# Layer norms of the last two runs turned by 32x32 squares and a DRAM round trip, in halves

### What is the reference?

```python
def _ln(x):
    mu = jnp.mean(x, axis=-1, keepdims=True)
    var = jnp.mean(jnp.square(x - mu), axis=-1, keepdims=True)
    return (x - mu) * jax.lax.rsqrt(var + 1e-6)

# x (8, 256, 256), cond (8, 256), ada_w (256, 6 * 256), ssm_w1 and ssm_w2 (256, 256),
# ff_w1 (256, 512), ff_w2 (512, 256); all float32
emb = jnp.dot(jax.nn.silu(cond), ada_w) + ada_b
shift_msa, scale_msa, gate_msa, shift_mlp, scale_mlp, gate_mlp = jnp.split(emb, 6, axis=-1)
norm = _ln(x) * (1.0 + scale_msa[:, None]) + shift_msa[:, None]
h = jax.nn.gelu(jnp.dot(norm, ssm_w1) + ssm_b1, approximate=False)
x = x + gate_msa[:, None] * (jnp.dot(h, ssm_w2) + ssm_b2)
norm2 = _ln(x) * (1.0 + scale_mlp[:, None]) + shift_mlp[:, None]
hf = jax.nn.gelu(jnp.dot(norm2, ff_w1) + ff_b1, approximate=True)
return x + gate_mlp[:, None] * (jnp.dot(hf, ff_w2) + ff_b2)
```

### Which lines change?

Run 6 is turned by squares as well as run 7. The squares are formed from every eighth feature instead of from 32 neighbours, so that each half (one sequence of the group) goes out in one store of 2 KB per partition and comes back in one load of 512-byte pieces, into a layout in which layer 2's features lie even in one chunk and odd in the other. TensorE's transposes of runs 4 and 5 and of the modulation's rows read every second column to agree with that, and the rows of `ff_w1` are laid out so on the host. Both turns are put ahead of the stores of results in the sync engine's list. ScalarE's and VectorE's lists are rearranged around them: ScalarE splits run 6's norm between two gelus of run 5 and normalises run 7 after run 5's last split of h. TensorE's list loses the transposes of run 6. With `TURNED` at 6, `tile_cols` takes every second column of `h` for the down product of run 6 too.

```diff
@@ -48,8 +48,9 @@
 
     BY_HALVES = 2
 
-    TURNED = 7
+    TURNED = 6
     SQ = 32
+    BLOCKS = P // SQ
 
     SLOT = 32
     SLOTS = P // SLOT
@@ -67,8 +68,9 @@
 
         xres = sb("xres", [P, NG, TILES, D])
         xhat = sb("xhat", [P, 2, TILES, D])
-        squares = sb("squares", [P, D // SQ, HALVES, SQ, CT])
-        turned = sb("turned", [P, KD, GT])
+
+        squares = sb("squares", [P, HALVES, D // SQ, SQ, CT])
+        turned = sb("turned", [P, HALVES, BLOCKS, KD, SQ * CT])
         stats = sb("stats", [P, RUNS, TILES, 6])
         meanvar = sb("meanvar", [P, RUNS, TILES, 2])
         vareps = sb("vareps", [P, RUNS, TILES])
@@ -166,8 +168,8 @@
         xhat_ready = [sem(f"xhat_ready{i}") for i in range(RUNS)]
         transposed = sem("transposed")
         squares_ready = sem("squares_ready")
-        squares_stored = [sem(f"squares_stored{i}") for i in range(TURNED, RUNS)]
-        turned_loaded = [sem(f"turned_loaded{i}") for i in range(TURNED, RUNS)]
+        squares_stored = [[sem(f"squares_stored{i}_{hb}") for hb in range(HALVES)] for i in range(TURNED, RUNS)]
+        turned_loaded = [[sem(f"turned_loaded{i}_{hb}") for hb in range(HALVES)] for i in range(TURNED, RUNS)]
         norm_hi_ready = sem("norm_hi_ready")
         norm_lo_ready = sem("norm_lo_ready")
         up_done = sem("up_done")
@@ -225,11 +227,15 @@
 
             if i < TURNED:
                 return ps_tr[hb][:, k, :]
-            return turned[:, k, :].rearrange("q (p e) -> q p e", p=P // SQ)[:, :, CT * SQ * hb:CT * SQ * (hb + 1)]
+            return turned[:, hb, :, k, :]
 
         def by_squares(i, cols):
 
-            return cols if i < TURNED else cols.rearrange("q (p e) -> q p e", p=P // SQ)
+            return cols if i < TURNED else cols.rearrange("q (p e) -> q p e", p=BLOCKS)
+
+        def features(n, k):
+
+            return slice(P * k, P * (k + 1)) if n == 0 else slice(k, D, KD)
 
         def tile_cols(i, t, hidden):
 
@@ -296,16 +302,18 @@
 
             def turn(i):
 
-                rows = xhat_scratch[i - TURNED].rearrange("(c q) (p e) -> p q c e", q=SQ, p=P // SQ)
-                sp.wait_ge(squares_ready, TILES * (i - TURNED + 1))
-                for p in range(P // SQ):
-                    sp.dma_start(rows[p], squares[SQ * p:SQ * (p + 1), :, :, :, :].rearrange("q c h j t -> q c (h j t)")
-                                 ).then_inc(squares_stored[i - TURNED], 16)
-                if i > TURNED:
+                n = i - TURNED
+                for hb in range(HALVES):
+                    sp.wait_ge(squares_ready, TILES * n + CT * (hb + 1))
+                    sp.dma_start(xhat_scratch[n, hb], squares[:, hb, :, :, :].rearrange("p c j t -> p (c j t)")
+                                 ).then_inc(squares_stored[n][hb], 16)
+                if n > 0:
                     sp.wait_ge(norm_lo_ready, norm_count(i - 1, HALVES - 1))
-                sp.wait_ge(squares_stored[i - TURNED], 16 * (P // SQ))
-                sp.dma_start(turned[:, :, :], xhat_scratch[i - TURNED].rearrange("(k q) t -> q k t", q=P)
-                             ).then_inc(turned_loaded[i - TURNED], 16)
+                for hb in range(HALVES):
+                    sp.wait_ge(squares_stored[n][hb], 16)
+                    sp.dma_start(turned[:, hb, :, :, :].rearrange("r p k e -> r p (k e)"),
+                                 xhat_scratch[n, hb].rearrange("(p q) (c e) -> p (q c e)", q=SQ, e=SQ * CT)
+                                 .rearrange("p (r e) -> r p e", r=P)).then_inc(turned_loaded[n][hb], 16)
 
             def store(i, hb):
                 b = HALVES * group_of(i) + hb
@@ -314,10 +322,9 @@
                              xres[:, group_of(i), tile_span(hb), :].rearrange("p c f -> p (c f)")
                              ).then_inc(out_stored, 16)
 
-            store(4, 0)
+            turn(6)
             turn(7)
-            store(4, 1)
-            for i in range(5, LAST):
+            for i in range(NG, LAST):
                 for hb in range(HALVES):
                     store(i, hb)
             for t in range(TILES):
@@ -346,11 +353,11 @@
             def split_norm(i):
                 if i > 1:
                     act.wait_ge(up_done, chunk(i - 2, M[layer_of(i - 2)] - 1))
-                if i >= TURNED:
-                    act.wait_ge(turned_loaded[i - TURNED], 16)
                 for hb in range(HALVES):
                     if i < TURNED:
                         act.wait_ge(transposed, half_count(i, hb))
+                    else:
+                        act.wait_ge(turned_loaded[i - TURNED][hb], 16)
                     for k in range(KD):
                         act.activation(by_squares(i, norm_hi[:, i % 2, k, cols_of(hb)]), features_of(i, hb, k),
                                        ACT.Identity, scale=scale[:, k, half_count(i, hb) - 1:half_count(i, hb)]
@@ -431,9 +438,12 @@
             normalise(6)
 
             hidden_pair(5, 0)
+            gelu(5, 2)
             split_norm(6)
+            gelu(5, 3)
+            split_h(5, 2)
+            split_h(5, 3)
             normalise(7)
-            hidden_pair(5, 2)
 
             hidden_pair(6, 0)
             split_norm(7)
@@ -479,11 +489,11 @@
                         ALU.mult, ALU.subtract).then_inc(norm_lo_ready, 1)
 
             def turn_squares(i):
-                if i > TURNED:
-                    dve.wait_ge(squares_stored[i - 1 - TURNED], 16 * (P // SQ))
                 for t in range(TILES):
+                    if i > TURNED and t % CT == 0:
+                        dve.wait_ge(squares_stored[i - 1 - TURNED][t // CT], 16)
                     dve.wait_ge(xhat_ready[i], t + 1)
-                    dve.transpose(squares[:, :, t // CT, :, t % CT], xhat[:, i % 2, t, :].rearrange("p (c j) -> p c j", j=SQ)
+                    dve.transpose(squares[:, t // CT, :, :, t % CT], xhat[:, i % 2, t, :].rearrange("p (j c) -> p c j", j=SQ)
                                   ).then_inc(squares_ready, 1)
 
             def split_h(i, m):
@@ -607,17 +617,18 @@
             apply_gate(3, 1)
             split_h(4, 3)
 
+            turn_squares(6)
             ln_stats(7, whole)
             split_h(5, 0)
             split_h(5, 1)
             apply_gate(4, 0)
             split_norm(6, 0)
             split_norm(6, 1)
-            turn_squares(7)
             split_h(5, 2)
             split_h(5, 3)
 
             apply_gate(4, 1)
+            turn_squares(7)
             split_h(6, 0)
             split_h(6, 1)
             apply_gate(5, 0)
@@ -751,7 +762,7 @@
                     pe.wait_ge(xhat_ready[i], t + 1)
                     for k in range(KD):
                         mm = pe.transpose(ps_tr[hb][:, k, P * c:P * (c + 1)],
-                                          xhat[:, i % 2, t, P * k:P * (k + 1)], ident[:, :])
+                                          xhat[:, i % 2, t, features(layer_of(i), k)], ident[:, :])
                 mm.then_inc(transposed, 1)
 
             def up(i, m):
@@ -833,7 +844,7 @@
             def modulation_columns():
                 pe.wait_ge(gates_ready, 1)
                 for k in range(KD):
-                    mm = pe.transpose(ps_cols[:, P * k:P * (k + 1)], gate_rows[:, 0, P * k:P * (k + 1)], ident[:, :])
+                    mm = pe.transpose(ps_cols[:, P * k:P * (k + 1)], gate_rows[:, 0, features(1, k)], ident[:, :])
                 mm.then_inc(columns_ready, 1)
 
             def shift_product():
@@ -930,8 +941,6 @@
             pe.wait_ge(w_down_hi_ready[1], 1)
             pe.wait_ge(w_down_lo_ready[1], 1)
             down(4, 0)
-            transpose_xhat(6, 0)
-            transpose_xhat(6, 1)
             up(5, 2)
             up(5, 3)
             down(4, 1)
@@ -978,7 +987,7 @@
         "w1": chunks_inside(inputs["L0_cond_ssm_w1"]),
         "w2": chunks_inside(inputs["L0_cond_ssm_w2"]),
         "down_biases": _np.stack([inputs["L0_cond_ssm_b2"], inputs["L0_cond_ff_b2"]]),
-        "ff_w1": chunks_inside(inputs["L0_cond_ff_w1"]),
+        "ff_w1": _np.asarray(inputs["L0_cond_ff_w1"]).reshape(P, KD, -1),
         "ff_w2": chunks_inside(inputs["L0_cond_ff_w2"]),
     }
 
```

More of the change, by code:

```diff
@@ L991 @@
     args.append(nc.dram_tensor("gate_scratch", (2, B, 2, D), _mybir.dt.float32, kind="Internal").ap())
-    args.append(nc.dram_tensor("xhat_scratch", (1, D, 2 * x.shape[1]), _mybir.dt.float32, kind="Internal").ap())
+    args.append(nc.dram_tensor("xhat_scratch", (2, 2, P, x.shape[1] * D // P), _mybir.dt.float32, kind="Internal").ap())
     args.append(nc.dram_tensor("out_0_dram", arrays["in_x_dram"].shape, _mybir.dt.float32, kind="ExternalOutput").ap())
```

### What did one profiled run look like?

One profiled execution on the slowest core, in us unless ns is written; L12 is line 12 of the kernel. 1 busy time (PEld: TensorE's weight loads), 2 busy tenths in 40 slices (PEclk: granted clock), 3 DMA queues, 4 the chain that ended last, 5 costly groups with the idle time before them and its releaser, 6 DMA issues.

```text
span 92.2 us, 1738 instructions
## 1 busy us (share of the span) xinstructions
PE 85.6 (93%) x576; PEld 74.9 (81%) x576; DVE 59.8 (65%) x165; ACT 63.2 (69%) x142; POOL 60.2 (65%) x74
## 2 busy tenths in 40 slices
PE   5999999969999999959999999999999999999960
PEld 3788795668889689649898998988989888999950
DVE  1489988294985992795795679944624555524560
ACT  2766788993997989936999997977408979400000
POOL 3066865396967699997999949999970039254100
PEclk9999999999999999999999999999999999999997
DMA  2999999229999920000000000019283003003422
GB/s 42 341 370 389 400 300 232 82 52 261 418 411 420 412 89 7 0 0 4 0 0 0 0 7 0 0 62 252 60 277 145 7 0 114 0 0 114 169 95 78
DMA packets 6925, 12.92 MB, mean 140 GB/s; under 512 B 822, under 2 KB 2550, under 8 KB 6918
## 3 DMA queue, kind: packets, MB, share of 16 engines
q1 hardware_dynamic: 6630, 12.55, 39.5%
q10 hardware_dynamic: 288, 0.28, 1.0%
HBM read 10.18 MB, written 2.65 MB: 139 GB/s over the span
## 4 chain that ended last, share of the span: by engine, by line
PE 56%; DMA 10%; DVE 9%; SPq 7%; POOL 6%; issue 6%; ACT 1%; POOLq 0%; ACTq 0%
DMA w_up<-in_ff_w_dram 10%; PE ps_down L803 8%; PE ps_up L770 8%; PE ps_down L805 8%; PE ps_down L804 8%; PE ps_up L766 7%; PE ps_up L765 7%; POOL xres L697 4%; DVE norm_lo L475 3%; SPq L249 3%; PE ps_tr L753 3%; SPq L245 2%; DVE stats L455 2%; DVE h_lo L491 1%; SPq L256 1%
## 5 line engine op out<-in xcount | busy, mean ns | idle before, releaser
L697 POOL TENSOR_TENSOR xres<-xres,branch 128x512 f32<-128x512 f32 x14 | 17.9, 1294 | 11.4 <-DVE branch L501 11.4
L803 PE MATMUL ps_down<-w_down_hi,h_hi 128*128 128x256 f32 x80 | 23.0, 288 | 1.0 <-DVE h_lo L491 1.0
L805 PE MATMUL ps_down<-w_down_hi,h_lo 128*128 128x256 f32 x80 | 22.6, 283 | 0.0
L804 PE MATMUL ps_down<-w_down_lo,h_hi 128*128 128x256 f32 x80 | 22.6, 283 | 0.0
L491 DVE TENSOR_TENSOR h_lo<-ps_up,h_hi 128x512 fp32r<-128x512 f32 x24 | 15.5, 683 | 8.1 <-ACT h_hi L372 8.1
L690 POOL TENSOR_TENSOR xres<-xres,gate 128x512 f32<-128x512 f32 x16 | 20.5, 1303 | 0.1
L365 ACT ACTIVATE ps_up<-ps_up,up_bias 128x256 f32<-128x256 f32 x48 | 19.0, 462 | 1.9 <-PE ps_up L770 1.9
L455 DVE BATCH_NORM_STATS2 stats<-xres 128x6 f32<-128x256 f32 x32 | 11.8, 416 | 9.1 <-POOL xres L697 6.5
L765 PE MATMUL ps_up<-norm_hi,w_up_lo 128*128 128x512 f32 x44 | 17.7, 402 | 0.0
L342 ACT ACTIVATE xhat<-xres,mean_rstd,rstd 128x256 f32<-128x256 f32 x28 | 14.8, 618 | 3.8 <-POOL mean_rstd L670 3.7
L766 PE MATMUL ps_up<-norm_hi,w_up_hi 128*128 128x512 f32 x44 | 17.3, 392 | 0.0
(11 more groups left out here) (77 smaller groups left out, 108.2 us busy)
## 6 DMA issues: line engine op xcount, KB each, us to landing
gate<-gate_scratch SPq DMA_DIRECT2D x8, 512.0 KB, 7.9
xres<-in_x_dram SPq DMA_DIRECT2D x8, 256.0 KB, 5.0
out_dram<-xres SPq DMA_DIRECT2D x6, 256.0 KB, 2.0
ada_sb<-in_ada_w_dram SPq DMA_DIRECT2D x5, 256.0 KB, 5.9
w_up<-in_ff_w_dram SPq DMA_DIRECT2D x1, 512.0 KB, 9.6
w_down<-in_ff_w_dram SPq DMA_DIRECT2D x1, 512.0 KB, 6.0
xhat_scratch<-squares SPq DMA_DIRECT2D x4, 128.0 KB, 2.4
turned<-xhat_scratch SPq DMA_DIRECT2D x1, 512.0 KB, 4.1
```

Of the source, the lines that this page charges most:

```text
L697: pool.tensor_tensor(dst, dst, branch[:, i % 2, hb, :, :], ALU.add).then_inc(residual_done, 1)
L803: pe.matmul(dst, tile_cols(i, t, h_hi[:, i % 2, m, :]), w_down_hi[n][:, m, :], start=(m == 0), stop=False)
L804: pe.matmul(dst, tile_cols(i, t, h_hi[:, i % 2, m, :]), w_down_lo[n][:, m, :], start=False, stop=False)
L805: mm = pe.matmul(dst, tile_cols(i, t, h_lo[:, i % 2, m, :]), w_down_hi[n][:, m, :], start=False, stop=(m == M[n] - 1))
```

### What were the times without the change?

| | |
|---|---|
| time, median of 3 runs | 94.33 us (93.97 to 95.52) |
| the profiled execution's own time | 94.24 us |
| its span | 92.2 us |
| TensorE matmul busy | 85.6 us (93%), 576 instructions |
| VectorE busy | 59.8 us (65%) |
| ScalarE busy | 63.2 us (69%) |
| GpSimd busy | 60.2 us (65%) |
| chain that ended last | TensorE 56%, DMA 10%, VectorE 9%, sync queue 7%, GpSimd 6%, issue 6% |
| mean granted clock of TensorE | 0.995 |

### What happened to the run time?

New time over old: 1.0596, so slower.

The kernel after takes 100.14 us (median of 4 runs, 99.14 to 101.46) against 94.3 us before. The ratio of the runs is 1.0596, with a 95% interval of 1.0491 to 1.0702: slower by about 6%, outside the predicted range.

What follows compares the result with a forecast made beforehand. The prediction took TensorE to bound the kernel where the change acts: 94.33 - 0.87 (run 6's transposes) + 0.25 (stalls) = 93.7 us, between 93.1 and 95.0, with a chance of 0.89 for within 2%.

Steps and rivals of the forecast that it cites:

- TensorE bounds the stretch, and 0.87 us of transposes leave it: Where the change acts, TensorE works without gaps; removing run 6's eight transposes takes off 0.87 us, at best 93.46 us.
- the new layout adds nothing to TensorE: In TensorE's work, the permuted operands keep their shapes, so nothing is added.
- ScalarE splits each half in 0.85 us, and TensorE asks for the result at about the same time: Run 6's halves land near 58.3 and 59.1; ScalarE is done near 60.0, TensorE asks at 60.0: no slack.
- The sum for run 6: Run 6's chain from xhat at 52.7 through turning, store, load and ScalarE's split, done near 60.0 us.
- 0.25 us for stalls: Allowance for TensorE waiting on late operands, with a slip at run 6 passed on to run 7, not added again.
- The strongest way to the other side: Loads queue, 3 us each; TensorE stalls 2.2 us at run 6, some 1.7 at run 7; slower by over 2%: chance 0.07.
- estimates of 3 and 2.4: In run 6's trip through DRAM, 3 us for a half's load and 2.4 us for its store.
- Turning four tiles costs VectorE 1.42 us, and TensorE stalls for 0 to 0.5 us: Run 6's turning mostly hides behind arriving tiles, halves turned at about 52.9 and 53.6; TensorE then stalls 0 to 0.5 us.
- Run 7 comes just in time: Run 7's halves land near 69.1 and 70.1; its split ends near 71.0, against TensorE's demand at 71.27 us.

### Why was the prediction wrong?

The prediction was 93.7 us, a small gain; the kernel took 100.14, 5.8 us more than before.

**The main cause.** VectorE's low part of run 6's split (`norm_lo = turned * scale - norm_hi`) collides with GpSimd's additions to the residual. Three of its four pieces took 1.48 to 1.50 us instead of 0.48, each ending 0.28 us behind a GpSimd addition, as if it had been held until that was over. The four took 4.72 us instead of 1.68, and TensorE waited 2.70 us for the last in the middle of an up product. With nothing changed but GpSimd held until this split was done, the kernel took 95.19 us instead of 100.14, and TensorE's wait fell from 2.70 to 0.33 us. With the second tensor of the same instruction taken from PSUM instead of SBUF, and GpSimd not held, the pieces took 476 ns beside a busy GpSimd and the kernel 95.28 us. In the kernel before, additions put beside run 7's split stretched it from 1.68 to 4.47 us.

Why the change lets this happen: while TensorE turned run 6, the split read one tensor from PSUM (`ps_tr`) and one from SBUF, and those pieces took 450 to 487 ns although GpSimd was busy beside many of them. Turned through DRAM, run 6 has both tensors in SBUF. Run 7 had them there before too, but its split ran at 70.4 to 72.1 us, in a stretch where GpSimd was idle.

The Trainium skill, "SBUF — State Buffer", section "Who interferes with whom", says that VectorE's second read port is the one that GpSimd reads through, that a VectorE instruction with two inputs in SBUF contends with a GpSimd instruction that reads SBUF, and that one with at most one SBUF input, outside the two-port modes, does not. For this instruction the traces agree on both sides: three pieces of 1.48 to 1.50 us against four of 473 to 482 ns, beside the same additions. For another form they do not settle it, as is told further down.

**The second half of the loss.** Behind the gaps of 1.17 and 2.70 us the granted clock was half (0.52 from 68 to 72 us), and work that took 4.69 us before took 7.40. With 24 matmuls on zeros put into the gap and the split left slow, the clock stayed full and the kernel took 98.03 us, 2.1 less. A single gap of 1.55 us, made in the kernel before, left the clock alone.

Point by point, a step of the prediction first:

- *TensorE bounds the stretch, and 0.87 us of transposes leave it.* Right: 0.87 us went, though 1.2 us of waiting for `norm_hi` took its place, so that run 6's up product started 0.33 us later than before. That the new layout adds nothing to TensorE was not quite so. With run 6 turned by TensorE again and the rest of the change kept, the kernel took 95.15 us, a ratio to before of 1.0067 (1.0022 to 1.0111), and the transposes, which read every second column, took 0.96 us a run instead of 0.87.
- *ScalarE splits each half in 0.85 us, and TensorE asks for the result at about the same time.* **This is the step that failed.** The sum for run 6 has the high part of the split, which did take 1.71 us, and ends there, with 0.25 us for stalls. VectorE's low part has no term in it, and no reason is given for leaving it out. Nor is it asked which other engine runs at that time and where the operands now lie. This missing term measured 2.9 us between the high and the low part of TensorE's product, and 2.7 us of half clock behind it.
- *The strongest way to the other side is that the two loads land one after the other, giving 97.4 us.* Wrong cause. The loads landed in 2.7 to 3.6 us and the stores in 2.0 to 2.5, against estimates of 3 and 2.4, and ScalarE split run 6's second half right behind the first. The prediction did not see that a late operand costs more than its lateness.
- *Turning four tiles costs VectorE 1.42 us, and TensorE stalls for 0 to 0.5 us.* Mis-sized: 2.33 us and 1.17 us. Read with a stride of eight features, one transpose took 0.63 us instead of 0.40; read from neighbours again, 0.40, with GpSimd busy either way. That put off the first half by 0.45 us, and its load took 3.4 us instead of 3; together they make up most of the difference.
- *Run 7 comes just in time.* Right. The kernel after does not test it, as everything was 6 us late there: run 7's up product began 5.62 us after run 6's third, as before. But with the second tensor taken from PSUM, where little was late, TensorE waited 0.15 us for run 7's `norm_hi`, and with GpSimd held and the squares read from neighbours its timeline shows no wait there.

**What was left of the gain.** With GpSimd held and the squares read from neighbours the kernel took 94.43 us, a ratio of 1.0002 (0.9972 to 1.0032) to before. TensorE waited 0.69 us for run 6's high part in it, behind a first store that took 3.04 us to land. So even without the collision the change only broke even in that kernel: of the 0.87 us saved, 0.69 went into that wait, and the rest is within the interval.

**What stays open.** With the split turned into an instruction of one tensor in SBUF (a multiply and subtract by scalars), it was nearly as slow, 1160 to 1378 ns, and the kernel took 100.9 us. Two SBUF tensors are thus sufficient for the collision but not needed. The Trainium skill, "VectorE: DVE Perf Modes", section "Mode 2×_2P — use both read ports for one tensor", says that a `tensor_scalar` or copy from SBUF to SBUF uses the second read port as well, for the other half of its one tensor, even in fp32. The trace of before fits it in that a copy with a change of type (a cast) of 128x1024 took 0.69 us where a subtraction of 128x512 took 0.68; that this mode is what collided here was not tried by itself. Another row speaks against it: a `tensor_scalar` with two per-partition scalars, from SBUF to SBUF on 128x256, took 404 to 414 ns in the kernel before, as long as a transpose of the same size (404 ns). In the kernel with that form, on the other hand, each piece ended 149 to 154 ns behind a GpSimd addition, where the form with two tensors ended 280 to 286 ns behind one: about half the time for as many elements once the addition was over, which would fit two ports on one tensor. So it stays open why the form with one tensor collided.

### What carries over to other kernels?

When a tensor moves from PSUM to SBUF, look at every VectorE instruction that reads it: if all its tensors now lie in SBUF, it can take two to three times as long while GpSimd is adding beside it, as it did here, so place it where GpSimd is idle, or let GpSimd wait for it. As a price, count the GpSimd additions that fall beside it: here three of them held up three pieces by 1.0 us each. Price both parts of a split that feeds TensorE, not only the first. And count a stall of TensorE of a few microseconds at up to twice its length, as here, since the clock may be half behind it.

### What did the runs show of the hardware?

- The same VectorE instruction (`scalar_tensor_tensor` on 128x256 fp32) took 476 ns with one tensor in PSUM beside GpSimd's additions, 480 ns with both in SBUF and GpSimd idle, and in thirteen cases 0.9 to 1.5 us with both in SBUF beside GpSimd's additions. Each of the thirteen ended 280 to 286 ns behind the end of an addition. GpSimd's own additions were stretched less, from 1.29 to 1.54 us at most.
- VectorE's transposes of squares were not slowed by a busy GpSimd (404 ns), but by the stride of their source: 632 ns when each element lay 32 bytes from the last. TensorE's eight transposes of a run took 0.96 us instead of 0.87 when they read every second column.
- TensorE's clock stayed at 2.4 GHz behind one gap of 1.55 us, and fell to 1.2 GHz behind two, of 1.17 and 2.70 us, with 1.2 us of work between them; in another kernel it fell behind two of 0.62 and 2.73 us.
